# Node product of a graph-attention layer: no z columns beside it, and one PSUM bank for each of four pairs

**Profile.** The page is one execution under the profiler, slowest core; times in us unless marked ns, Lnnn a source line. Parts: engine busy times, 40 slices in busy tenths (PEclk is TensorE's granted clock), DMA queues, the critical chain, the costliest instruction groups (busy, mean ns, idle before and its releaser), DMA issues.

```text
span 997.7 us, 16837 instructions
## 1 busy us (share of the span) xinstructions
PE 975.6 (98%) x4776; PEld 473.6 (47%) x4776; DVE 808.1 (81%) x1788; ACT 877.4 (88%) x1586; POOL 203.2 (20%) x263
## 2 busy tenths in 40 slices
PE   8999999999999999999999999999999999999993
PEld 6876454444444444444444444444444444444441
DVE  6999999888787879788787878797887878789858
ACT  6899998989897989889897989899898989898783
POOL 0210221222221222212222212222122222121000
PEclk9999999999999999999999999999999999999997
DMA  9953999999999999999998999999998999998001
GB/s 214 240 96 65 200 215 212 175 197 169 167 170 185 168 187 152 182 154 188 160 170 165 170 200 157 183 151 184 166 171 165 168 172 169 198 156 152 1 1 45
DMA packets 157521, 160.64 MB, mean 161 GB/s; under 512 B 5391, under 2 KB 153358, under 8 KB 157454
## 3 DMA queue, kind: packets, MB, share of 16 engines
q0 software_dynamic: 135168, 134.23, 83.6%
q1 hardware_dynamic: 21950, 25.30, 8.8%
q10 hardware_dynamic: 336, 0.39, 0.1%
HBM read 285.73 MB, written 8.39 MB: 295 GB/s over the span
## 4 chain that ended last, share of the span: by engine, by line
PE 87%; DVE 6%; ACT 4%; issue 1%; SPq 1%; DMA 1%; ACTq 0%; DVEq 0%
PE psum L753 80%; PE psum L684 5%; ACT ms L511 2%; DVE mT L1052 1%; PE psum L672 1%; DMA xz<-in_x 1%; DVE gbuf L1018 1%; PE psum L725 0%; DVE raw L1032 0%; ACT gbuf L490 0%; DVE junk_v L1252 0%; ACT L544 0%; DVE xz L1305 0%; PE psum L767 0%; DVE e L996 0%
## 5 line engine op out<-in xcount | busy, mean ns | idle before, releaser
L753 PE MATMUL psum<-gbuf,ms 128*128 128x512 f16 x3840 | 831.8, 379 | 0.3 <-ACT ms L511 0.3
L511 ACT ACTIVATE ms<-mT,s 128x512 bf16<-128x512 bf16 (+1 forms) x1024 | 668.4, 707 | 65.5 <-PE psum L753 21.1
L753 PEld LDWEIGHTS psum<-gbuf,ms 128*128 128x128 bf16 x3840 | 374.2, 98 | 453.4 <-DVE gbuf L1018 3.5
L1052 DVE STREAM_TRANSPOSE mT<-xz 128x2048 uint32<-128x2048 uint32 x62 | 143.2, 2311 | 89.7 <-ACT ms L511 86.1
L392 POOL DMA_DIRECT2D raw<-in_adj x132 | 123.2, 941 | 362.5 <-DVE mT L1052 335.6
L1052 DVE STREAM_TRANSPOSE mT<-raw 128x2048 uint32<-128x2048 uint32 x66 | 152.3, 2308 | 5.6 <-ACT ms L511 2.0
L392 POOL DMA_DIRECT2D xz<-in_adj x124 | 79.1, 644 | 337.7 <-DVE mT L1052 307.6
L1032 DVE TENSOR_SCALAR raw<-raw 128x8192 bf16<-128x8192 bf16 x32 | 73.2, 2287 | 3.4 <-issue 1.6
L1032 DVE TENSOR_SCALAR xz<-xz 128x8192 bf16<-128x8192 bf16 x31 | 70.4, 2271 | 0.0
L684 PE MATMUL psum<-wg,gbuf 128*128 128x276 f32 x256 | 65.7, 398 | 2.1 <-DVE junk_v L863 1.0
L684 PEld LDWEIGHTS psum<-wg,gbuf 128*128 128x128 f32 x256 | 45.8, 189 | 12.3 <-ACT gbuf L449 1.4
(11 more groups left out here) (165 smaller groups left out, 546.5 us busy)
## 6 DMA issues: line engine op xcount, KB each, us to landing
raw<-in_adj POOLq DMA_DIRECT2D x132, 512.0 KB, 9.2
xz<-in_adj POOLq DMA_DIRECT2D x124, 512.0 KB, 9.0
xz<-in_x SPq DMA_DIRECT2D x16, 512.0 KB, 3.7
out_rows<-xz SPq DMA_DIRECT2D x15, 512.0 KB, 3.7
xz<-in_x SPq DMA_DIRECT2D x28, 256.0 KB, 12.7
xz<-in_x SPq DMA_DIRECT2D x4, 128.0 KB, 2.8
out_rows<-xz SPq DMA_DIRECT2D x4, 128.0 KB, 1.8
xz<-in_x ACTq DMA_DIRECT2D x4, 64.0 KB, 2.8
```

The lines of the kernel that those rows point to most:

```text
L511: act.activation(ms[:, (u % 2) * UT + j, 0:width], src[:, 0:width], ACT.Copy, scale=factor[:, u * UT + j:u * UT + j + 1]).then_inc(scaled, 1)
L753: i = pe.matmul(acc[b][k][:, :], ms[:, t % SLOTS, k * P:(k + 1) * P], g[:, t, :, :].rearrange("p s d -> p (s d)"), start=(t == 0), stop=(t ...
L1052: dve.transpose(mT[u % 2][:, :, :, :], src[:, u % 2]).then_inc(transposed, 1)
```

**Starting point.**

| what | before |
|---|---|
| time, median of 3 (lowest to highest) | 1000.0 us (999.49 to 1000.4) |
| the profiled execution: time, span | 999.45 us, 997.7 us |
| TensorE (PE) busy | 975.6 us, 98% |
| ScalarE (ACT) busy | 877.4 us, 88% |
| VectorE (DVE) busy | 808.1 us, 81% |
| GpSimd (POOL) busy | 203.2 us, 20% |
| mean granted TensorE clock | 0.993 |

**Computes.**

```python
h = jnp.maximum(_layernorm(x, axis=-1), 0.0)
# _L0_gnn_ref(h, adj, 1, W_gcn, W_att, a_att):
logx = logmap0(x, c)
Wx = logx[:, 1:] @ W_gcn                     # node product; here logmap0 is a scale per row
tmp = jnp.concatenate([jnp.zeros((N, 1), x.dtype), Wx], axis=1)
fun7 = proj(expmap0(tmp, c), c)
h_in = logmap0(fun7, c)                      # again a scale per row, with a floor on the norm
h = h_in @ W_att
e = h @ a_att[:F_] + (h @ a_att[F_:]).T
att = jax.nn.softmax(jnp.where(adj > 0, e, MASK_FILL), axis=1)
h_prime = att @ h
emb = proj(jax.nn.elu(h_prime), c)
out = expmap0(jax.nn.sigmoid(logmap0(emb, c)), c)
# result: x + out
```

**Change tried.** The product loses its z columns. The bound on the norm of z comes instead from the last 32 columns of the copied product: the sum of their magnitudes (`z_bounds`, once for eight tiles, read from SBUF), divided by a bound on how much these 32 columns of W_att can stretch a row, which comes from the row sums of their Gram matrix (`column_norms`, `column_bound`, `gram_sums`, `gram_top`, a square root on ScalarE, `smallest_norm`). The product of a pair fits in one PSUM bank, and four banks are used in turn.

```diff
 WIDE_NORM = 1024.0
-ZB = 20
+ZB = 32
 Z_SAFE = 1.02 * math.sqrt(ZB) * ACOSH_MIN
...
         hTp = acc[0][0:2]
-        zp = [psum[:, 2:4, :], psum[:, 4:6, :]]
+        ZBUF = 4
+        zp = [psum[:, 2 + i, :].rearrange("p (e d) -> p e d", e=2) for i in range(ZBUF)]
         a2b = acc[1][1][:, 0:D]
-        Z0, F0, Z1 = D - 1 - ZB, D - 1, 2 * D - 1
+        F0, Z1 = D - 1, 2 * D - 1
+        gram = wgT[0:ZB, 0, 0:ZB]
         wide_turn, wide_top = acc[1][0:2]
...
                     act.activation(kappa, sc[:, 13:14], ACT.Sqrt, scale=1.01).then_inc(kappa_ready, 1)
+                    act.wait_ge(gram_bound, 1)
+                    act.activation(sc[0:4, 23:24], sc[0:4, 22:23], ACT.Sqrt, scale=Z_SAFE * Z_SAFE).then_inc(gram_root, 1)
                     act.wait_ge(var_ready, 1)
...
                     i = pe.matmul(pm[:, 0:D], ones_b, w_squares[:, h, :], start=(h == 0), stop=(h == DH - 1))
+                for h in range(DH):
+                    i = pe.matmul(pm[0:ZB, D:D + ZB], wa[:, h, D - ZB:D], wa[:, h, D - ZB:D],
+                                  start=(h == 0), stop=(h == DH - 1))
                 i.then_inc(w_summed, 1)
+
+            def gram_sums():
+                pe.wait_ge(gram_set, 2)
+                pe.matmul(pm2[0:4, D:D + ZB], ones[0:ZB, 0:4], gram, start=True, stop=True).then_inc(gram_summed, 1)
 
...
                 pe.wait_ge(hT_copied, n + 1)
-                after(pe, z_copied, n - 1)
-                after(pe, z_bounded, n - 1)
+                after(pe, z_copied, n - (ZBUF - 1))
                 for e in range(2):
                     if e == 1 and ahead is not None:
                         turn(ahead)
                     for h in range(DH):
-                        i = pe.matmul(zp[n % 2][:, e, Z0:Z1], hT[n % 2][:, h, e, :], wg[:, h, Z0:Z1],
+                        i = pe.matmul(zp[n % ZBUF][:, e, :], hT[n % 2][:, h, e, :], wg[:, h, F0:Z1],
                                       start=(h == 0), stop=(h == DH - 1))
...
                     column_norms()
+                if n == 11:
+                    gram_sums()
                 if n == 25:
...
                         if t == 0:
-                            pe.wait_ge(z_copied, PAIRS - 1)
-                            pe.wait_ge(z_bounded, PAIRS - 1)
+                            pe.wait_ge(z_copied, PAIRS - 2)
                         if t == 3:
...
                 dve.tensor_reduce(sc[:, 13:14], pm[:, 1:D], AX.X, ALU.max).then_inc(kappa2_ready, 1)
+                dve.tensor_scalar(gram, pm[0:ZB, D:D + ZB], -1.0, None, ALU.mult).then_inc(gram_set, 1)
+                dve.wait_ge(gram_set, 1)
+                dve.tensor_tensor(gram, gram, pm[0:ZB, D:D + ZB], ALU.max).then_inc(gram_set, 1)
                 step(dve.tensor_scalar(limit, ident[0:4, 2:3], WIDE_NORM - WIDE_T, WIDE_T, ALU.mult, ALU.add))
-                step.go(dve.scalar_tensor_tensor(out=limit, in0=ident[0:4, 3:4], scalar=-(WIDE_T + Z_SAFE), in1=limit,
+                step.go(dve.scalar_tensor_tensor(out=limit, in0=ident[0:4, 3:4], scalar=-WIDE_T, in1=limit,
                                                  op0=ALU.mult, op1=ALU.add))
 
+
+            def gram_top():
+                dve.wait_ge(gram_summed, 1)
+                step(dve.tensor_reduce(sc[0:4, 22:23], pm2[0:4, D:D + ZB], AX.X, ALU.max))
+                dve.tensor_scalar(sc[0:4, 22:23], sc[0:4, 22:23], NORM_FLOOR2, None, ALU.max).then_inc(gram_bound, 1)
+
+            def smallest_norm():
+                dve.wait_ge(gram_root, 1)
+                step(dve.tensor_scalar(sc[0:4, 23:24], sc[0:4, 23:24], ident[0:4, 3:4], -1.0, ALU.mult, ALU.mult))
+                step(dve.tensor_tensor(limit, limit, sc[0:4, 23:24], ALU.add))
 
...
                 dve.wait_ge(z_multiplied, n + 1)
-                dve.tensor_scalar(xz_t[:, 2 * n:2 * n + 2, :], zp[n % 2][:, :, F0:Z1], 1.0, None, ALU.mult)\
+                dve.tensor_scalar(xz_t[:, 2 * n:2 * n + 2, :], zp[n % ZBUF][:, :, :], 1.0, None, ALU.mult)\
                    .then_inc(z_copied, 1)
-                dve.tensor_reduce(zb[:, 2 * n:2 * n + 2], zp[n % 2][:, :, Z0:F0], AX.X, ALU.add,
+
+            def z_bounds(c):
+                cols = slice(c * CT, (c + 1) * CT)
+                dve.wait_ge(z_copied, (c + 1) * CP)
+                dve.tensor_reduce(zb[:, cols], xz_t[:, cols, D - ZB:D], AX.X, ALU.add,
                                   apply_absolute_value=True).then_inc(z_bounded, 1)
...
                 dve.wait_ge(z_copied, cs.stop // 2)
-                dve.wait_ge(z_bounded, cs.stop // 2)
+                dve.wait_ge(z_bounded, cs.stop // CT)
                 step.go(dve.scalar_tensor_tensor(out=ntv[:, cs], in0=r_[:, cs], scalar=-1.0, in1=xz_t[:, cs, 0],
...
                     h_square(n + 2)
+                if n % CP == CP - 1:
+                    z_bounds(n // CP)
                 if n == 5:
                     square_weights()
                 if n == 9:
                     column_bound()
+                if n == 13:
+                    gram_top()
                 if n == 17:
                     variance()
                 if n == 19:
                     q_square()
+                if n == 20:
+                    smallest_norm()
                 if n == 21:
```

More of the change, by code:

```diff
@@ L198, in gnn_kernel @@
         w_summed = sem("w_summed")
+        gram_set = sem("gram_set")
+        gram_summed = sem("gram_summed")
+        gram_bound = sem("gram_bound")
+        gram_root = sem("gram_root")
         kappa_ready = sem("kappa_ready")
```

**Outcome.** Run time stayed within half a per cent, down by 0.15%.

The kernel after takes 998.51 us (median of 19 runs, 997.64 to 999.29) against 1000.0 us before (19 runs, 998.92 to 1000.61): the ratio is 0.9985 with a 95% interval of 0.9978 to 0.9992, 1.5 us faster. The profiled execution took 998.51 us, its span is 996.8 us.

The account below looks back on a forecast made before the run. TensorE was taken to set the pace up to about pair 18, VectorE from 60 us on; 1000.0 - 2.4 + 0.3 = 997.9 us, taken as 997.8 us for fewer TensorE stalls, range 996.0 to 999.6 us.

Parts of the forecast that it names:

- The likeliest class: Whole kernel: faster by over 0.2%, chance 0.56, against 0.37 for within 0.2% and 0.07 for slower by over 0.2%.
- just room: First 18 pairs of the node stage: ScalarE and VectorE can just follow a pace of 2.17 us, saving 0.135 us per pair.
- head start: 2.4 us gained over the first 18 pairs, carried through the later stretch because TensorE's full-pace product then starts that much earlier.
- The case named as ending not faster: ScalarE or arriving x rows hold the first 18 pairs at 2.30 us, only added VectorE reads remain: 1000.5 us.
- four reads and two steps: From 60 us on, VectorE: four 256-element reads cost 1.4 us, two dependent steps at pair 20 some 0.4 us.
- A loss of 0.3 us: From 60 us on, VectorE: new reads and steps against 1.4 us given back by 13 small sums, about 0.3 us lost.
- shorter columns buy nothing there: From 60 us on VectorE is the bound, so the product's shorter columns gain no time.
- The two further buffers: From 60 us on they only let TensorE run ahead of VectorE, the engine that limits it.
- fewer stalls of TensorE: Whole kernel: they give a little more, so 997.8 us was taken instead of the summed 997.9 us.
- The small sum's price of 0.11 us: Sum over z columns on VectorE: shows 0.19 us, next instruction starts 0.11 us after it; 13 give back 1.4 us.

**Why the prediction was right in its range and too high in its gain.**

The kernel takes 998.5 us, inside the range of 996.0 to 999.6 us, but the gain is 1.5 us where 2.2 us was forecast. The likeliest class, faster by over 0.2%, was missed: the ratio is 0.9985 (0.9978 to 0.9992). Below, a copy is VectorE's copy of one pair's product, the first comparison is its first adjacency work, right behind the copy of pair 18, and the later stretch goes from there to the comparison of the third quarter of the first row block. Distances up to the first comparison are counted from the copy of pair 2.

- **The main cause of the gain is the narrower product.** With the product alone cut from 276 to 256 columns, all else as before, the kernel took 997.99 us against 999.85 us, the median of the kernel before in the runs beside it. The pace of a pair on TensorE went from 2.30 to 2.17 us, just as worked out from the columns. Of the 1.69 us by which that kernel reached the first comparison sooner, 1.36 us arose in pairs 17 and 18, where VectorE had waited for the product. With the small sums of the z columns alone left out the kernel took 998.95 us, and only 0.10 us of that was gained ahead of the first comparison.
- **The step that failed: VectorE has "just room" for a pace of 2.17 us in the first 18 pairs, so that each pair brings 0.135 us.** That read VectorE's 18.60 busy us of 20 in the window from 40 to 60 us as room in every pair. TensorE did run at the 2.30 us read for it, but VectorE was just as slow: from the copy of pair 5 to the first comparison its idle time ahead of copies was in two waits only, of 0.42 and 0.74 us, ahead of pairs 17 and 18. From pair 4 to pair 16 TensorE's products and VectorE's copies both took 27.97 us, 2.33 us a pair. With the narrower product alone VectorE still needed 27.90 us between these copies, of its own work. A head start of 18 times 0.135 = 2.4 us could not be taken; that kernel reached the first comparison 1.69 us sooner, and the full change 1.12 us sooner. The case named as ending not faster had ScalarE or the x rows hold the first 18 pairs; VectorE's own work, which did hold most of them, was not named.
- **The changes to VectorE's work were counted only in the later stretch.** The forecast charged four reads and two steps behind the first comparison, and neither new work nor dropped small sums ahead of it. Between the copies of pairs 4 and 16 the kernel after needs 28.60 us, the kernel before 27.97 us. With the work for the bound left out it is 26.62 us. So in these pairs that work costs 1.98 us, against 12 small sums of 0.11 us = 1.3 us that it replaces: three reads of 256 elements at about 0.32 us, four Gram operations that cost 0.31 and 0.28 us by twos, and a wait of 0.35 us whose cause stays open, but which is gone with that work. Over the whole kernel, leaving it out of the kernel after gave 996.09 us instead of 998.51 us. The gain of the narrower product is partly paid back to it.
- **The later stretch came out near its forecast partly by luck.** A loss of 0.3 us was forecast (its terms, 1.8 us of new work less 1.4 us of small sums, give 0.4 us); it went from 55.72 to 55.64 us, a gain of 0.1 us. Both terms were too large: with the small sums alone left out of the kernel before, this stretch became 0.78 us shorter and not 1.4 us, because VectorE then waited for TensorE at its end, and the new work cost 1.38 us and not 1.8 us, as the kernel after without it shows (54.26 us). That shorter columns buy nothing there was wrong by some 0.3 us: with the narrower product alone the stretch took 55.39 us.
- **That the head start would be carried to the end was right.** At the comparison of the third quarter the kernel after is 1.01 us ahead in its trace, and its profiled execution took 0.94 us less (998.51 against 999.45 us). Behind it TensorE's product runs full, with 0.3 us of waits over 3840 matmuls.
- **The two further buffers were judged right in kind.** They were said to let TensorE run ahead of the engine that limits it, and fewer stalls of TensorE were given 0.1 us. With two buffers of one bank in place of four the kernel took 998.42 us, and reached the first comparison after the same 36.50 us. The Trainium skill (Perfetto Trace Analysis, Optimization Strategy) says that a gap which keeps returning on the engine that should be saturated "can mean there isn't enough SBUF/PSUM for the next tile to be allocated". Here the gaps of TensorE late in the stage were not of that sort: it was busy for 18.59 us of the 20 from 60 to 80 us with four banks and for 18.85 us with two, and VectorE got to its copies at the same distances, but for that of pair 30, 0.27 us later with two, a delay that was gone at the next copy.
- **The small sum's price of 0.11 us was read well**, from the start of the next instruction and not from the 0.19 us of its record. The Trainium skill (Perfetto Trace Analysis, Optimizing Scalar/DVE Operations) says that the latency in the profile is about twice an operation's fixed cost, since half of it overlaps the next instruction; for this small operation the trace agrees roughly, with 0.19 and 0.11 us. It also says that grouping small operations can help a saturated engine: a read of 256 elements for four pairs costs about 0.32 us where four small sums cost 0.44 us, so the grouping itself gained, and the Gram work and a wait took more than that back.

**What to carry to other kernels.**

Where two engines are both over 90% busy in a stage, look at where in the stage the idle time of each lies before one of them is given the pace: here VectorE was busy for 18.60 us of 20 and still had no wait for the product from pair 5 to pair 16, and most of what a faster TensorE could remove lay in the two pairs behind. Price new small operations wherever they are issued, not only where the engine is known to be full. And before a cheap check is replaced by a cheaper one, compare with the kernel that has the main edit alone: here it was as fast as the whole change or faster (997.99 us against 998.51 us; the intervals of the two ratios, 0.997 to 0.999 and 0.9978 to 0.9992, overlap). Its trace has the comparison of the third quarter 91.32 us after the copy of pair 2, against 92.14 us with the whole change.

**What was not expected.**

- The two engines lie within 0.2 us a pair of each other. Between the copies of pairs 4 and 16 VectorE needs 2.33 us a pair before, 2.38 us after and 2.22 us without the work for the bound, where TensorE's pace is 2.30 us with the wide product and 2.17 us with the narrow one. Less work on VectorE alone gained 0.10 us up to the first comparison, a narrower product alone 1.69 us, both together (the kernel after without the bound's work) 1.89 us.
- The Gram products look free on TensorE and are not: the products of two neighbouring pairs start 2.88 us apart where they and the column sums stand between, against 2.62 us before with a wider product and 2.48 us with the narrower product alone, and 2.46 us instead of 2.17 us around the single small product with ones. This time was off the path, since VectorE was the later one there.

```profile
28.56 2.00 PE L698 MATMUL psum<-wg,gbuf 128*128 128x256 f32 x8
30.39 0.38 PE L672 MATMUL psum<-ms 128*128 128x256 bf16 x2
30.71 0.31 PE L674 MATMUL psum<-gbuf 128*32 128x32 f32 x4
...
31.44 1.89 PE L698 MATMUL psum<-wg,gbuf 128*128 128x256 f32 x8
...
37.95 1.89 PE L698 MATMUL psum<-wg,gbuf 128*128 128x256 f32 x8
39.77 0.22 PE L680 MATMUL psum<-gbuf,ones 32*4 32x32 f32 x2
...
40.41 1.89 PE L698 MATMUL psum<-wg,gbuf 128*128 128x256 f32 x8
```

These are TensorE's rows of the kernel after around both places (start us, us, engine, line, operation): the added records themselves are 0.31 and 0.22 us long.
